# LSTM recurrence: cell update and both halves of h as scans, output gate's products last

### What is the reference?

```python
x_proj = jnp.einsum('btd,gd->btg', x, W_ih) + b_ih + b_hh
...
def step(carry, xp):
    h, c = carry
    gates = xp + h @ W_hh.T
    i, f, g, o = jnp.split(gates, 4, axis=-1)
    c = jax.nn.sigmoid(f) * c + jax.nn.sigmoid(i) * jnp.tanh(g)
    h = jax.nn.sigmoid(o) * jnp.tanh(c)
    return ((h, c), h)
_, hs = jax.lax.scan(step, (h0, c0), jnp.swapaxes(x_proj, 0, 1))
```

### What does the change do?

The recurrent weights are negated and the order of the first two gates is swapped. The cell update is one `tensor_tensor_scan` over four columns, which writes its running values to PSUM; it uses c/2 and the reciprocal of c/2 that the step before left. Two scans, of three and of six columns, give the high and the low part of h; neither reads the other. The high part is rounded by adding and subtracting a large constant, the low part also uses a reciprocal of 1 + tanh_o. The tanh of c is written to two columns of PSUM. In TensorE's order all three products of the output gate stand last. The full h is written after both parts. VectorE has eight instructions of its own in a step, with the piece of other work behind them.

```diff
@@ -328,7 +328,10 @@
 PIECE = 52
 NPIECE = 10
 LAG = 13 * PERIOD
-GATES = [0, 1, 2, 3]
+GATES = [1, 0, 2, 3]
+GRID = 1.5 * 2.0 ** 13
+C_FLOOR = 1e-30
+X_FLOOR = -1.0 + 2.0 ** -24
 FIRST_GUESS = float(0x5F3759DF)
 
 
@@ -355,13 +358,15 @@
         win = ph.sb("win", [P, 4, P])
         bias = ph.sb("bias", [P, 4, P])
         wtmp = ph.sb("wtmp", [P, 4, P])
-        tanhs = ph.sb("tanhs", [P, 4])
+        cell = ph.sb("cell", [P, 12])
+        cell_add, cell_mul = cell[:, 0:4], cell[:, 4:11:2]
         tanh_o = ph.sb("tanh_o", [P, 1])
-        terms = ph.sb("terms", [P, 2])
-        c_twice = ph.ps("c_twice", [P, 1])
-        tanh_c = ph.sb("tanh_c", [P, 1])
+        out_mul = ph.sb("out_mul", [P, 6])
+        c_and_tanh = ph.ps("c_and_tanh", [P, 10])
+        c_steps, c_twice, out_add = c_and_tanh[:, 0:4], c_and_tanh[:, 3:4], c_and_tanh[:, 4:10]
         warm = ph.sb("warm", [P, 1])
-        h_parts = ph.sb("h_parts", [P, NH, 2], F16)
+        h_high = ph.sb("h_high", [P, NH, 3], F16)
+        h_low = ph.sb("h_low", [P, NH, 6], F16)
         gates = [ph.ps(f"gates{b}", [P, P, 3]) for b in range(2)]
         gate_o = [ph.ps(f"gate_o{b}", [P, P]) for b in range(2)]
         largest = ph.sb("largest", [P, 2])
@@ -371,7 +376,8 @@
         gates_ready, gate_o_ready = ph.sem("gates_ready"), ph.sem("gate_o_ready")
         tanhs_ready, tanh_o_ready = ph.sem("tanhs_ready"), ph.sem("tanh_o_ready")
         c_ready, c_kept, tanh_c_ready = ph.sem("c_ready"), ph.sem("c_kept"), ph.sem("tanh_c_ready")
-        high_ready, low_ready, full_ready = ph.sem("high_ready"), ph.sem("low_ready"), ph.sem("full_ready")
+        high_ready, low_ready = ph.sem("high_ready"), ph.sem("low_ready")
+        c_inverted, x_ready, x_inverted = ph.sem("c_inverted"), ph.sem("x_ready"), ph.sem("x_inverted")
 
         ring = ph.sb("ring", [P, NRING, G])
         dist = ph.sb("dist", [P, 3, G])
@@ -427,22 +433,23 @@
             def step(n):
                 t, i = divmod(n, P)
 
-                def part(w, g, k):
+                high, low = h_high[:, (n - 1) % NH, 2:3], h_low[:, (n - 1) % NH, 5:6]
+
+                def part(w, g, h):
                     o = gate_o[t % 2][:, i:i + 1] if g == 3 else gates[t % 2][:, i, g:g + 1]
-                    return nc.tensor.matmul(o, wrec[:, w, g, :], h_parts[:, (n - 1) % NH, k:k + 1], start=False,
-                                            stop=True, skip_group_check=True)
+                    return nc.tensor.matmul(o, wrec[:, w, g, :], h, start=False, stop=True, skip_group_check=True)
 
                 pe.wait_ge(high_ready, n + 1)
                 for w in range(2):
                     for g in range(3):
-                        part(w, g, 0)
-                for w in range(2):
-                    part(w, 3, 0)
+                        part(w, g, high)
                 pe.wait_ge(low_ready, n + 1)
-                part(0, 0, 1)
-                part(0, 1, 1)
-                part(0, 2, 1).then_inc(gates_ready, 1)
-                part(0, 3, 1).then_inc(gate_o_ready, 1)
+                part(0, 0, low)
+                part(0, 1, low)
+                part(0, 2, low).then_inc(gates_ready, 1)
+                part(0, 3, high)
+                part(1, 3, high)
+                part(0, 3, low).then_inc(gate_o_ready, 1)
 
             def beside(v):
                 q, r = quad_at(v, 2), v % PERIOD
@@ -485,13 +492,14 @@
             def step(n):
                 t, i = divmod(n, P)
                 act.wait_ge(gates_ready, n + 1)
-                nc.scalar.activation(tanhs[:, 0:3], gates[t % 2][:, i, :], ACT.Tanh,
+                nc.scalar.activation(cell[:, 2:7:2], gates[t % 2][:, i, :], ACT.Tanh,
                                      scale=unscale).then_inc(tanhs_ready, 1)
                 act.wait_ge(gate_o_ready, n + 1)
                 nc.scalar.activation(tanh_o[:, :], gate_o[t % 2][:, i:i + 1], ACT.Tanh,
                                      scale=unscale).then_inc(tanh_o_ready, 1)
                 act.wait_ge(c_ready, n + 1)
-                nc.scalar.activation(tanh_c[:, :], c_twice[:, :], ACT.Tanh, scale=0.5).then_inc(tanh_c_ready, 1)
+                nc.scalar.activation(out_add[:, 0:5:4], c_twice.broadcast_to([P, 2]), ACT.Tanh,
+                                     scale=0.5).then_inc(tanh_c_ready, 1)
 
             def shift(q, h):
 
@@ -544,7 +552,7 @@
                 k = 1.0 if g == 2 else 0.5
                 s.mark(nc.vector.tensor_scalar(win[:, g, :], T.wih[:, cols], k, None, ALU.mult))
                 s.mark(nc.vector.tensor_scalar(bias[:, g, :], T.bias_rows[:, 0, cols], k, None, ALU.mult))
-                s.mark(nc.vector.tensor_scalar(wtmp[:, g, :], T.whh[:, cols], k / 2, None, ALU.mult))
+                s.mark(nc.vector.tensor_scalar(wtmp[:, g, :], T.whh[:, cols], -k / 2, None, ALU.mult))
             s.sync()
             nc.vector.tensor_reduce(largest[:, 0:1], wtmp[:, :, :], AX.XY, ALU.max,
                                     apply_absolute_value=True).then_inc(largest_ready, 1)
@@ -561,29 +569,42 @@
             s.sync()
             s.done(nc.vector.tensor_copy(wrec[:, 0, :, :], wtmp[:, :, :]))
             s.done(nc.vector.tensor_tensor(wrec[:, 1, :, :], wtmp[:, :, :], wrec[:, 0, :, :], ALU.subtract))
-            nc.vector.memset(c_twice[:, :], 0.0).then_inc(weights_ready, 1)
-            nc.vector.memset(tanhs[:, 3:4], 0.0).then_inc(c_kept, 1)
-            nc.vector.memset(h_parts[:, NH - 1, 0:1], 0.0).then_inc(high_ready, 1)
-            nc.vector.memset(h_parts[:, NH - 1, 1:2], 0.0).then_inc(low_ready, 1)
+            nc.vector.memset(cell[:, 0:1], 1.0)
+            nc.vector.memset(cell[:, 1::9], C_FLOOR)
+            nc.vector.memset(cell[:, 3:4], 0.0)
+            nc.vector.memset(out_mul[:, 0:1], 0.0)
+            nc.vector.memset(out_mul[:, 2:3], 1.0)
+            nc.vector.memset(out_mul[:, 3:4], -1.0)
+            nc.vector.memset(out_add[:, 1:2], -GRID)
+            nc.vector.memset(out_add[:, 2:3], GRID)
+            nc.vector.memset(out_add[:, 3::2], 0.0).then_inc(weights_ready, 1)
+            nc.vector.memset(cell[:, 8:9], 1 / C_FLOOR).then_inc(c_inverted, 1)
+            nc.vector.memset(h_high[:, NH - 1, :], 0.0).then_inc(high_ready, 1)
+            nc.vector.memset(h_low[:, NH - 1, :], 0.0).then_inc(low_ready, 1)
 
             def step(n):
                 dve.wait_ge(tanhs_ready, n + 1)
+                dve.wait_ge(c_inverted, n + 1)
+                nc.vector.tensor_tensor_scan(out=c_steps, data0=cell_mul, data1=cell_add, initial=1.0,
+                                             op0=ALU.mult, op1=ALU.add).then_inc(c_ready, 1)
+                dve.wait_ge(tanh_o_ready, n + 1)
+                nc.vector.tensor_scalar(out_mul[:, 1::4], tanh_o.broadcast_to([P, 2]), X_FLOOR, 1.0, ALU.max,
+                                        ALU.add).then_inc(x_ready, 1)
+                dve.wait_ge(x_ready, n + 1)
+                nc.vector.reciprocal(out_mul[:, 4:5], out_mul[:, 1:2]).then_inc(x_inverted, 1)
+
+                dve.wait_ge(tanh_c_ready, n + 1)
+                nc.vector.tensor_tensor_scan(out=h_high[:, n % NH, :], data0=out_mul[:, 0:3], data1=out_add[:, 0:3],
+                                             initial=0.0, op0=ALU.mult, op1=ALU.subtract).then_inc(high_ready, 1)
+                dve.wait_ge(x_inverted, n + 1)
+                nc.vector.tensor_tensor_scan(out=h_low[:, n % NH, :], data0=out_mul[:, :], data1=out_add[:, :],
+                                             initial=0.0, op0=ALU.mult, op1=ALU.subtract).then_inc(low_ready, 1)
+                dve.wait_ge(c_ready, n + 1)
+                nc.vector.tensor_scalar(cell[:, 1::9], c_twice.broadcast_to([P, 2]), 0.5, C_FLOOR, ALU.mult,
+                                        ALU.add).then_inc(c_kept, 1)
+                nc.vector.tensor_tensor(T.hid_t[:, n:n + 1], out_mul[:, 1:2], out_add[:, 0:1], ALU.mult)
                 dve.wait_ge(c_kept, n + 1)
-                nc.vector.scalar_tensor_tensor(out=terms[:, :], in0=tanhs[:, 0:2], scalar=1.0, in1=tanhs[:, 2:4],
-                                               op0=ALU.add, op1=ALU.mult, accum_out=c_twice[:, :]).then_inc(c_ready, 1)
-
-                dve.wait_ge(tanh_c_ready, n + 1)
-                dve.wait_ge(tanh_o_ready, n + 1)
-                nc.vector.scalar_tensor_tensor(out=h_parts[:, n % NH, 0:1], in0=tanh_o[:, :], scalar=1.0,
-                                               in1=tanh_c[:, :], op0=ALU.add, op1=ALU.mult).then_inc(high_ready, 1)
-                nc.vector.scalar_tensor_tensor(out=T.hid_t[:, n:n + 1], in0=tanh_o[:, :], scalar=1.0,
-                                               in1=tanh_c[:, :], op0=ALU.add, op1=ALU.mult).then_inc(full_ready, 1)
-                dve.wait_ge(full_ready, n + 1)
-                dve.wait_ge(high_ready, n + 2)
-                nc.vector.tensor_tensor(h_parts[:, n % NH, 1:2], T.hid_t[:, n:n + 1], h_parts[:, n % NH, 0:1],
-                                        ALU.subtract).then_inc(low_ready, 1)
```

(3 more changed lines are left out.)

### What did one profiled run look like?

The page is one execution under the profiler, slowest core; times in us unless marked ns, Lnnn a source line. Parts: engine busy times, 40 slices in busy tenths (PEclk is TensorE's granted clock), DMA queues, the critical chain, the costliest instruction groups (busy, mean ns, idle before and its releaser), DMA issues. The chain is left out here.

```text
span 8221.7 us, 184444 instructions
## 1 busy us (share of the span) xinstructions
PE 4932.7 (60%) x58839; PEld 3253.2 (40%) x58912; DVE 5540.9 (67%) x30793; ACT 3013.1 (37%) x14890; POOL 312.8 (4%) x566
## 2 busy tenths in 40 slices
PE   4555555555555555555555555554368699899799
PEld 3444444444444444444444444443334222444344
DVE  7666666666666666666666666666466779777644
ACT  3333333333333333333333333333210600577333
POOL 0000000000000000000000000000000700000011
PEclk6555555555555555555555555555579879999899
DMA  1000000000000000000000000000036000000000
GB/s 43 13 13 13 13 13 13 13 13 13 13 13 13 13 13 13 12 13 13 13 13 13 13 13 13 13 13 3 2 122 207 25 0 0 2 0 0 23 4 5
DMA packets 87484, 160.01 MB, mean 19 GB/s; under 512 B 7415, under 2 KB 17567, under 8 KB 86561
## 3 DMA queue, kind: packets, MB, share of 16 engines
q1 hardware_dynamic: 86561, 148.83, 5.8%
HBM read 146.71 MB, written 2.10 MB: 18 GB/s over the span
## 5 line engine op out<-in xcount | busy, mean ns | idle before, releaser
L432 PE MATMUL lstm_gates<-lstm_h_parts,lstm_wrec 128*128 128x1 f16 x36864 | 2080.3, 170 | 2896.7 <-DVE lstm_h_parts L577 2888.5
L432 PEld LDWEIGHTS lstm_gates<-lstm_h_parts,lstm_wrec 128*128 128x128 f16 x36864 | 1630.5, 107 | 3499.2 <-DVE lstm_h_parts L577 3488.4
L488 ACT ACTIVATE lstm_tanhs<-lstm_gates 128x3 f32<-128x3 f32 x4096 | 707.4, 173 | 2771.5 <-PE lstm_gates L432 2771.3
L432 PE MATMUL lstm_gate_o<-lstm_h_parts,lstm_wrec 128*128 128x1 f16 x12288 | 1440.7, 165 | 0.0
L577 DVE SCALAR_TENSOR_TENSOR lstm_h_parts<-lstm_tanh_o,lstm_tanh_c 128x1 f16<-128x1 f32 x4096 | 664.4, 162 | 970.3 <-ACT lstm_tanh_c L494 970.3
L572 DVE SCALAR_TENSOR_TENSOR lstm_terms<-lstm_tanhs 128x2 f32<-128x2 f32 x4096 | 656.1, 160 | 773.5 <-ACT lstm_tanhs L488 549.5
L596 DVE RECIPROCAL lstm_rec<-lstm_dist 128x52 f32<-128x52 f32 (+1 forms) x2560 | 1171.7, 461 | 4.2 <-issue 4.2
L494 ACT ACTIVATE lstm_tanh_c<-lstm_c_twice 128x1 f32<-128x1 f32 x4096 | 700.9, 171 | 947.7 <-DVE lstm_terms L572 947.7
L432 PEld LDWEIGHTS lstm_gate_o<-lstm_h_parts,lstm_wrec 128*128 128x128 f16 x12288 | 961.1, 104 | 0.0
L455 PE MATMUL lstm_acc<-msg,lstm_wt 128*128 128x128 f32 x2048 | 780.9, 488 | 38.1 <-DVE lstm_wt L604 38.1
L583 DVE TENSOR_TENSOR lstm_h_parts<-hid_t,lstm_h_parts 128x1 f16<-128x1 f32 x4096 | 666.5, 163 | 165.6 <-DVE hid_t L579 12.9
(11 more groups left out here) (253 smaller groups left out, 5690.7 us busy)
## 6 DMA issues: line engine op xcount, KB each, us to landing
lstm_ring<-in_adj SPq DMA_DIRECT2D x256, 256.0 KB, 2.7
gnn_ring<-in_adj SPq DMA_DIRECT2D x64, 1024.0 KB, 5.3
w<-in_w SPq DMA_DIRECT2D x2, 1364.0 KB, 8.2
heads_cos<-in_cos SPq DMA_DIRECT2D x32, 64.0 KB, 2.1
heads_sin<-in_sin SPq DMA_DIRECT2D x32, 64.0 KB, 2.0
out<-x SPq DMA_DIRECT2D x8, 256.0 KB, 2.3
w<-in_w SPq DMA_DIRECT2D x2, 512.0 KB
heads_wqk<-in_wqk SPq DMA_DIRECT2D x1, 768.0 KB, 4.3
```

Source lines behind the costliest of these rows:

```text
L432: return nc.tensor.matmul(o, wrec[:, w, g, :], h_parts[:, (n - 1) % NH, k:k + 1], start=False, stop=True, skip_group_check=True)
L488: nc.scalar.activation(tanhs[:, 0:3], gates[t % 2][:, i, :], ACT.Tanh, scale=unscale).then_inc(tanhs_ready, 1)
```

### What were the times without the change?

| | |
|---|---|
| Timed, median of 3 | 8220.81 us (8220.24 to 8224.72) |
| Profiled execution, span | 8221.7 us |
| Busy, whole span | PE 60%, PE weight loads 40%, DVE 67%, ACT 37%, POOL 4% |
| Recurrence, about 313 to 6190 us | granted TensorE clock 0.51; DVE busy 3955.93 of 5877 us |
| L583 and L586 (DVE, one column), mean of one | 163 ns, 152 ns |
| Starts of L577, L579, L583, L586 in one step | 2993.13, 2993.21, 2993.39, 2993.47 us |
| Starts of L488, L491 (ACT) in that step | 2993.89, 2993.96 us |

### What was predicted before the run?

Bound by the chain of one LSTM step, 1.43 us, 4,096 times. Savings of 0.11 and 0.05 us less 0.01 us make 0.15 us a step, 0.61 ms: about 7,605 us, range 7,470 to 7,880.

### Faster or slower?

Run time went down by 8.8%.

| | before | after |
|---|---|---|
| Time | 8220.6 us | 7500.9 us |
| Ratio, with 95% interval | 1 | 0.9124 (0.9104 to 0.9143) |
| Span of the profiled execution | 8221.7 us | 7497.9 us |
| VectorE busy, whole span | 67% | 83% |
| One step, high half of h to the next | 1.43 us | 1.26 us |

An execution is now and then some 180 us longer, in the kernel before too (8402 us beside 8219 us), and the times here leave those out; the median of all four runs of the changed kernel, 7590.88 us, mixes two of each kind.

What follows compares the result with a forecast made beforehand.

Steps and rivals of the forecast that it cites:

- the early low half and the output gate's products put last: TensorE's last three gate products: start at 2993.50 instead of 2993.61, right after the first six; 0.11 us saved a step.
- The cell update without an accumulator read: VectorE, cell update's start to tanh(c): a four-column scan makes it 0.21 us instead of 0.26; 0.05 us saved a step.
- the charge of 0.01 us for the longer scan of the high half: VectorE's high half of h: the three-column scan costs perhaps 0.01 us more a step than the earlier instruction.
- the open risk of the forecast: VectorE nearly full: the 52-column piece should just fit before the next cell update; otherwise up to 0.05 us lost most steps.
- The strongest rival: Short scans cost 0.1 us more each; step grows about 0.07 us, to 8,500 us; a slower kernel was given 0.06.

### Why was the prediction right, and why the gain was 100 us larger?

**The main cause: the low half of h no longer waits for the full h.** The forecast was that, made by a scan of its own, it would follow the high half by 0.08 us and its three gate products would start when the first six are through, 0.11 us earlier a step. The time from the first product to the tanh of the gates fell from 0.549 to 0.444 us. With the low half computed from the full h again, and all else as changed, the kernel took 7946.0 us against 7500.9. That is 445 us of the 719.7. In the loop it is 0.106 us a step, of which 0.093 is this stretch and the remainder a later queue on VectorE; 12 us lie behind the loop, at a lower granted clock (0.84 against 0.89 between 600 and 900 us after it).

**The order of the products counts only together with that.** The forecast's sum took the early low half and the output gate's products put last as one term, and it was one: the new order alone, in the kernel before, gave 8219.6 us against 8220.6, since the low half then came last anyway. With the low half early, putting the order back cost 216 us (7717.1 us). In that kernel the stretch from the first product to the tanh of the gates was 0.495 us, so the early low half by itself gives half of the 0.105 us (0.549 to 0.495), and the order gives the other half only behind it.

**The cell update without an accumulator read.** 0.05 us a step was forecast from the 0.26 us between its start and tanh(c). Measured 0.262 to 0.209 us; with the old form put back the kernel took 7732.5 us, 232 us more, of which 218, or 0.053 us a step, in the loop.

**What was mis-sized.** The prediction, 7,605 us, was 104 us above the 7500.9 measured; it forecast 0.15 us a step and the timeline shows 0.173, the whole loop 0.176. The term that failed is the charge of 0.01 us for the longer scan of the high half: three columns took 162 ns, as one column did before (162), and the way from tanh(c) to the high half got shorter instead, 0.203 to 0.190 us. The tanh of c now goes to PSUM and takes 157 ns, against 171 to SBUF before, and against 171 for the tanh of the output gate, which goes to SBUF in the changed kernel too. No run changed the destination alone, so that share is read from the traces and the cause of the 0.013 us is not isolated. A shorter tanh into PSUM fits the Trainium skill, "ScalarE: Activation LUTs", section "Step-by-step: what each stage is for", that PSUM is ScalarE's lower-latency destination.

The three differences, 0.105, 0.053 and 0.013 us, and 0.003 elsewhere, make 0.174 us, some 710 us of the 720. The prediction had no term for the rest. In the kernel before, the low half now and then started late, as this row of the waits between 2000 and 4000 us shows (us in total, times, longest us):

```profile
DVE lstm_h_parts L583 <- DVE hid_t L579: 4.7, 12, 0.4
```

The changed kernel has no such wait there. At that rate, 12 in 1,391 steps, it is about 14 us over the loop (an estimate); what made these waits long is not shown.

**VectorE's queue, the open risk of the forecast.** The piece of other work, in 10 of 16 steps a reciprocal of at most 52 columns, was expected 0.43 us behind the high half and the next cell update after 0.86 us, just fitting. The timeline shows 0.43 and 0.87, and steps with a 52-column piece last 1.260 us like those without (1.261). With these reciprocals replaced by copies, 1,585 steps fitted into 2000 us, exactly as many as with them, although VectorE had been busy 1826 of these 2000 us; with reciprocals of 64 columns in 8 of 16 steps the kernel took 7504.8 us. So the loss of up to 0.2 ms that was left open did not occur.

**The strongest rival** supposed a fixed cost of 0.1 us more for each short scan, and with it 8,500 us. Scans of 3, 4 and 6 columns took 162, 175 and 166 ns, so a 512-column scan of 1225 ns had been rightly read as a normal fixed cost and about 2 ns a column.

### What carries over to other kernels?

In a chain of tiny instructions, count what each waits for, not how long it takes: a result derived from another result of the same engine costs another 0.18 to 0.19 us here, while an independent recomputation costs 0.08 us, even if it is more arithmetic. An order of work on the consumer is worth something only once the last input comes early enough; price such edits together. A busy share of 91% in the loop (1826 of 2000 us) says nothing until the timeline shows whether the next critical instruction has to queue.

### What did the runs show of the hardware?

- Short VectorE instructions of about 0.16 us start 0.08 us apart if independent (3000.58 and 3000.66), so half of each duration lies over the next. This agrees with the Trainium skill, "Perfetto Trace Analysis", section "Optimizing Scalar/DVE Operations", by which profiled latency is about twice the engine-busy time, since the write acknowledgement overlaps with the next instruction.
- Reading PSUM showed no surcharge on VectorE. Instructions that read PSUM alone or with SBUF took 149 ns (two columns of c, L603) and 144 ns (the full h, L605, begun 0.06 us behind L603), and one that read SBUF alone 163 ns (L591). The high half, begun right behind ScalarE's tanh of c in both kernels, took 162 ns with SBUF sources before and 162 ns with PSUM among them now. The same section of the Trainium skill puts VectorE's access at about 60 ns on SBUF and 125 ns on PSUM; the measurement decides.
- A reciprocal of 64 columns took 0.53 to 0.55 us, and of 52 columns 0.46; with the low half made from the full h, or with the 64 columns, the next instruction could start about 0.08 us before the end of either.
- A cell update that queued behind a 64-column reciprocal took 0.16 us in the mean, and 0.17 in the steps without one; tanh(c) followed it 0.191 us after its start instead of 0.207, which gave back most of a delay of 0.020 us.
